# Two decoder layers on one Trainium2 core: the attention maxima's split moves from GpSimd to VectorE, a weight split moves two steps later, and the first loads are queued one by one

## The chip, the cores and the metric

The kernel runs on one core of one Trainium2 chip. The core's engines are TensorE (PE in the profile; its weight loads are shown apart, as PEld), VectorE (DVE), ScalarE (ACT), GpSimd (POOL) and SyncE (SP), which issues nearly all of the DMAs. Each engine works through its own list of instructions in order; what one engine must have from another is waited for on semaphores. The metric is the time of one execution on the device in microseconds (us), lower is better.

## The reference

x has 8 batches of 512 tokens by 512; the context has 8 batches of 77 rows by 384. Two layers follow each other. Cut to what matters:

```python
def L0(x, y):                                  # cross attention, feed-forward
    q = layernorm(x) @ Wq;  k, v = split(layernorm(y) @ Wkv)       # 16 heads of 32
    x = x + softmax(q @ k.T * 32**-0.5) @ v @ Wproj + bproj
    return x + gelu(layernorm(x) @ W1 + b1) @ W2 + b2              # 512 -> 2048 -> 512

def L1(x, context):                            # self attention, cross attention, feed-forward
    h = layernorm(x)
    x = x + mha(h, h)                          # 16 heads of 32, 512 keys
    x = x + mha(layernorm(x), context)         # 16 heads of 32, 77 keys
    return x + gelu(layernorm(x) @ w1.T + b1) @ w2.T + b2

return L1(L0(x, ctx), ctx)                     # all in float32
```

## The kernel before

**Number format.** Every matrix product is made from operands split in two: a high half, the value rounded to the fp32r format that TensorE reads, and a low half, the value minus its high half. Each product is then three matmuls (high by high, low by high, high by low). So each tensor that goes into a product needs two instructions, a copy that rounds (names ending in `h`, or the first half of a tile) and a subtraction (names ending in `l`, or the second half).

**Stages.** Keys and values of the context for both layers (tiles `kv_*`), L0's cross attention, L0's feed-forward, L1's self attention (`L1sa_*`), L1's cross attention, L1's feed-forward. Stages overlap a little at their seams: the first pieces of the next one are done within the last batch of the one before. The order of work on each engine is written out by hand, step by step; the scheduling is the order of the instructions in each engine's program.

**Self attention.** A step n is half of a head: 32 steps per batch, 256 in all, about 3.4 us each; head h has steps 2h and 2h + 1, n % 32 is the place of a step in its batch. In step n PE makes the scores of step n + 8 (`scores`, L1044), of which only the row maxima are wanted; they lie in one PSUM tile, so each scores instruction waits until the maximum of the step before has been taken (`e_mx`). DVE takes that maximum (`maximum`, L1225, into `nmax`, negated). Once both steps of a head are done, the head's four columns of negative maxima are split into `mm` (four high columns, four low ones). This is `m_split`, on POOL: a copy L1324 and a subtraction L1326, at odd n for the head (n + 7) // 2, that is the head whose second maximum DVE takes in this very step n. PE transposes `mm` (`m_transposed`, L1066, reported as `L1sa_o<-ident,L1sa_mm`) at even n, in the step after; the transposed maxima go by DMA into the operand `stack_q`, so that the second scores product (`scores_T`, keys on the partitions, two steps ahead) comes out with the maximum subtracted. ACT exponentiates it (`E`, L1151), ACT or POOL rounds it (`Eh`), POOL (even steps) or DVE (odd steps; all of the last 12) subtracts (`El`, L1317 and L1233), and PE multiplies by the values (`PV`). Once in four heads, a group, the sums are put in place by DMA, then at n % 8 == 1 POOL adds two parts (`o_sum`, L1339) and DVE inverts the row sums in two pieces of 1.68 us each (`o_inverse`, L1239, the second one written at the head of the next step), POOL scales at n % 8 == 2 (`o_scaled`), and ACT and DVE split the transposed result (`oTh`, `oTl` L127).

DVE's program for a step is: the second half of `o_inverse`, the output units' sums, `maximum(n + 8)`, `o_lo` (`oTl`), `e_lo(n + 1)` (`El`, even n), the first half of `o_inverse`, the low halves of q, k and v. POOL's is: `o_scaled`, `e_hi(n + 1)`, `o_sum`, `e_lo(n + 1)` (odd n), `m_split` (odd n), then the placing of values.

**Weights of self attention.** Eight chunks of 512 KB (`raw0` to `raw7`) are loaded by SP during the last batch (number 7) of L0's feed-forward, chunk i once PE has finished the second product of that batch's step i. That feed-forward has 16 steps j per batch; ACT's program in a step is the gelu of step j (L328), its rounding (L340), and in the last batch, where j is in `SA_WEIGHTS`, the rounding of one chunk (`weights_hi`, L168), which waits for the chunk's load. DVE subtracts (`weights_lo`) in the same step. In the steps of `SA_FIRST_TILES` self attention's first input tiles are transposed by PE and split.

**The kernel's start.** SP issues the context in two halves and then the four weights of keys and values (768 KB each), all without a wait between them; PE transposes the context, ACT and DVE split it (`kv_cTh`, `kv_cTl`), ACT and DVE split the first weight, and the products begin.

Of the kernel before, what the change touches and what calls it, by code (L numbers as in the profile page):

```python
# [13 lines left out]
ALU = mybir.AluOpType  # L14
# [9 lines left out]
TT = S // P  # L24
# [80 lines left out]
def f32(ap):  # L105
    return ap.bitcast(F32)
# [549 lines left out]
SA_FIRST = [("q", 0), ("k", 0), ("V", 0)]  # L656
SA_EARLY = [("q", 1), ("k", 1), ("V", 1), ("V", 2), ("V", 3)]

SA_WEIGHTS = (5, 6, 7, 8, 9, 10, 11, 12)
SA_FIRST_TILES = (8, 9, 11, 12)  # L660

SA_EMITTED = (1, 2, 3, 4)
# [15 lines left out]
def self_attention(nc, ph, block, cst, ff, h_in, x_biased, x_out, wq, bq, wk, bk, wv, bv, wo):  # L678
# [10 lines left out]
    nmax = ph.sb("nmax", [P, 2, TT])  # L689
    mm = ph.sb("mm", [P, 2, 2 * TT], F32R)  # L690
# [43 lines left out]
    for b in range(1, B):  # L734
        for t, half in enumerate(SA_T_HALVES):
            kind, ahead, i, _ = halves[half][-1]
            n = b - 1 + ahead
# [144 lines left out]
    def o_lo(dve, g):  # L882
        dve.wait_ge(e_oh.sem, e_oh.no(g))
        add_lo(nc, oTl[:, g % G, :], oTh[:, g % G, :], onorm[:, :], None).then_inc(e_ol.sem, e_ol.unit)
# [46 lines left out]
    def main(ca):  # L931
# [286 lines left out]
        @block.vector  # L1218
        def _(dve):
            def maximum(n):  # L1220
                h = n // 2
                dve.wait_ge(e_s.sem, e_s.no(n))
                if h >= 2:
                    dve.wait_ge(e_mm.sem, e_mm.at(h - 2, 1))
                nc.vector.reduce_max(nmax[:, h % 2, 2 * (n % 2):2 * (n % 2) + 2], s_bank[:, :, :], AX.X, negate=True)\  # L1225
                    .then_inc(e_mx.sem, e_mx.unit)

            def e_lo(n):
                by = EH_BY[n]
                dve.wait_ge(e_eh[by].sem, e_eh[by].no(kth(EH_BY, n)))  # L1230
                if n >= 2:
                    dve.wait_ge(e_pv.sem, e_pv.no(n - 2))
                nc.vector.tensor_tensor(El[:, n % 2, :], E[:, n % 3, :], f32(Eh[:, n % 2, :]), ALU.subtract)\  # L1233
                    .then_inc(e_el["dve"].sem, 1)

            def o_inverse(g, half):
                dve.wait_ge(e_oln.sem, e_oln.no(4 * g + 3))
                cols = slice(half * S // 2, (half + 1) * S // 2)
                nc.vector.reciprocal(OLN[:, 2, cols], OLN[:, 2, cols]).then_inc(e_ri.sem, e_ri.unit)  # L1239

            def finish(kind, b, i):
                bank = pj[no[kind, b, i] % 2]
                if kind == "V":
                    dve.wait_ge(e_v.sem, e_v.no(b * TT + i))
                    add_lo(nc, V[:, i, 1, :], V[:, i, 0, :], bank[:, :], None).then_inc(e_vl.sem, e_vl.unit)
                elif kind == "O":
                    dve.wait_ge(rx_full[i % 2].sem, rx_full[i % 2].no((b * TT + i) // 2))
                    dve.wait_ge(e_unit.sem, done(kind, b, i))
                    nc.vector.tensor_tensor(rx[:, i % 2, :], bank[:, :], rx[:, i % 2, :], ALU.add)\
                        .then_inc(e_res.sem, e_res.unit)  # L1250
                else:
                    dve.wait_ge(e_qkh.sem, e_qkh.no(qk_no(b, i, kind)))
                    add_lo(nc, parts[kind][:, 1, :], parts[kind][:, 0, :], bank[:, :],
                           (bqs if kind == "q" else bk)[:, i:i + 1]).then_inc(e_qkl.sem, e_qkl.unit)

            for kind, i in SA_FIRST:
                if kind == "q" and i == 0:
                    dve.wait_ge(e_bqs.sem, e_bqs.no(0))
                finish(kind, 0, i)
                if kind == "k":  # L1260
                    ff.h_stats(dve, B - 1)
            for b in range(B):
                for n in steps_of(b):
                    s = n % STEPS
                    if n % 8 == 2 and n >= 10:
                        o_inverse((n - 10) // 8, 1)
                    for u in evacs[n]:
                        if u[0] == "O":
                            finish(*u)
                    if n + LEAD_S < PAIRS:  # L1270
                        maximum(n + LEAD_S)
                    for g in range(GROUPS):
                        if n == 8 * g + (17 if g % G == 0 else 11):
                            o_lo(dve, g)
                    if 0 <= n + 1 < PAIRS and EL_BY[n + 1] == "dve":
                        e_lo(n + 1)
                    if n % 8 == 1 and n >= 9:
                        o_inverse((n - 9) // 8, 0)
                    for u in evacs[n]:
                        if u[0] != "O":  # L1280
                            finish(*u)
                    for t in range(TT):
                        if n == SA_EMITTED[t] - 1 - LEAD_S:
                            ff.h_norm(dve, B - 1, t)
                    if n == -2:
                        ff.emitted(dve, B - 1)
                    for t, half in enumerate(SA_T_HALVES):
                        if half // 2 + half % 2 == n % STEPS and n >= 0 and b + 1 < B:
                            h_lo(dve, b + 1, t)
                    if b == B - 1 and s in CA_AHEAD.stats:  # L1290
                        ca.statistics(dve, CA_AHEAD.stats.index(s))
                    if b == B - 1 and s in CA_AHEAD.norms:
                        ca.normalise(dve, 0, CA_AHEAD.norms.index(s))
                    if b == B - 1 and s - 1 in CA_AHEAD.transposes:
                        ca.hi(dve, 0, CA_AHEAD.transposes.index(s - 1))
                    if b == B - 1 and s in CA_AHEAD.weights:
                        ca.weights_lo(dve, CA_AHEAD.weights.index(s))
            o_inverse(GROUPS - 1, 0)
            o_inverse(GROUPS - 1, 1)
            ca.first_low(dve)  # L1300

        @block.gpsimd
        def _(pool):
# [8 lines left out]
            def e_lo(n):  # L1312
                by = EH_BY[n]
                pool.wait_ge(e_eh[by].sem, e_eh[by].no(kth(EH_BY, n)))
                if n >= 2:
                    pool.wait_ge(e_pv.sem, e_pv.no(n - 2))
                nc.gpsimd.tensor_tensor(El[:, n % 2, :], E[:, n % 3, :], f32(Eh[:, n % 2, :]), ALU.subtract)\  # L1317
                    .then_inc(e_el["pool"].sem, 1)

            def m_split(h):  # L1320
                pool.wait_ge(e_mx.sem, e_mx.no(2 * h + 1))
                if h >= 2:
                    pool.wait_ge(e_mt.sem, e_mt.no(h - 2))
                nc.gpsimd.tensor_copy(mm[:, h % 2, 0:TT], nmax[:, h % 2, :]).then_inc(e_mm.sem, 1)  # L1324
                pool.wait_ge(e_mm.sem, e_mm.at(h, 0))
                nc.gpsimd.tensor_tensor(mm[:, h % 2, TT:2 * TT], nmax[:, h % 2, :], f32(mm[:, h % 2, 0:TT]),  # L1326
                                        ALU.subtract).then_inc(e_mm.sem, 1)

            def place_v(b, j, tiles=slice(0, TT)):
                h = b * H + j  # L1330
# [30 lines left out]
            for b in range(B):  # L1361
                for n in steps_of(b):
# [6 lines left out]
                        o_sum((n - 9) // 8)  # L1369
                    if 0 <= n + 1 < PAIRS and EL_BY[n + 1] == "pool":  # L1370
                        e_lo(n + 1)
                    if n % 2 and 0 <= n + 7 < PAIRS:
                        m_split((n + 7) // 2)
                    for t in range(TT):
                        if n == SA_EMITTED[t] - LEAD_S:
                            ff.h_out(pool, B - 1, t)
# [47 lines left out]
def context_kv(nc, ph, block, cst, ctx_in, layers):  # L1424
# [61 lines left out]
    def main(ca):  # L1486
# [14 lines left out]
        def _(sp):  # L1501
            for i in range(2):
                half = slice(i * B // 2, (i + 1) * B // 2)
                sp.dma_start(x[:, half, :], ctx_in[half].rearrange("b l d -> l b d")).then_inc(e_x[i].sem, e_x[i].unit)
            load_weights(sp, wt, 0, 2 * NL)
            for kind, layer, i in own:
                if kind == "T":
                    continue
# [1029 lines left out]
```

## Time and profile before

| | |
|---|---|
| three runs | 3221.64, 3225.45, 3225.96 us; median 3225.45 |
| profiled execution, its own time | 3222.38 us |
| its span in the trace | 3220.6 us |
| PE busy | 97% of the span (granted clock 0.99 on average) |
| DVE, ACT, POOL busy | 56%, 49%, 41% |
| self attention's maxima, L1225 | 256 of 1213 ns on DVE |
| self attention's `El` | 122 of 2459 ns on POOL, 134 of 1320 ns on DVE |

The time of an execution is a little longer than the span, which goes from its first instruction to its last. Busy time is the time in which an engine worked on an instruction; waiting is not in it. PE is the engine with nearly all of the span; the other three have idle time, but not evenly over the stages.

### The profile page before, as it was taken

The numbers are of one execution on the slowest core, as the hardware profiler recorded it, in microseconds if no ns is written. First come the engines' busy times: TensorE is split into PE (matmuls) and PEld (weight loads), VectorE is DVE, ScalarE is ACT, GpSimd is POOL, SyncE is SP. The second block draws the span as 40 slices with busy tenths as digits, with TensorE's granted clock in tenths as the row PEclk, the third lists the DMA queues.
The fourth block names the chain that finished last, engine by engine and source line by source line (L and its number), as shares of the span: only waits on it lengthen the run. The fifth ranks groups of instructions, "written<-read, shape, count | busy, mean of one in ns | idle before, by whom it ended". The sixth has DMA issues, their size and how long they took to land.

```text
span 3220.6 us, 41879 instructions
## 1 busy us (share of the span) xinstructions
PE 3127.2 (97%) x14480; PEld 2489.7 (77%) x14480; DVE 1815.1 (56%) x2854; ACT 1574.4 (49%) x2984; POOL 1312.7 (41%) x1357
## 2 busy tenths in 40 slices
PE   8899999999999988999999999889999999999999
PEld 6688878888888876777777777568887888888887
DVE  5888864233332237888788888868887422222221
ACT  4666653222222236777777777756666422222222
POOL 1545531323333316666666766635545111111110
PEclk9999999999999999999999999989999999999999
DMA  6323232111111124344344434432222311111110
GB/s 213 91 74 89 84 112 89 46 40 53 53 53 53 61 97 112 96 122 129 107 107 124 121 99 120 109 99 79 84 78 78 124 38 40 40 40 40 40 40 13
DMA packets 215056, 264.33 MB, mean 82 GB/s; under 512 B 78470, under 2 KB 100590, under 8 KB 214846
## 3 DMA queue, kind: packets, MB, share of 16 engines
q1 hardware_dynamic: 214334, 260.87, 27.4%
q8 instruction: 116, 1.90, 0.2%
q10 hardware_dynamic: 512, 0.79, 0.1%
q14 instruction: 94, 0.77, 0.1%
HBM read 125.12 MB, written 60.42 MB: 58 GB/s over the span
## 4 chain that ended last, share of the span: by engine, by line
PE 84%; DVE 6%; issue 3%; SPq 2%; ACT 2%; DMA 2%; POOL 1%; ACTq 0%; DVEq 0%; POOLq 0%
PE L1sa_o L1089 5%; PE L1ff_f L114 4%; PE L1ff_f L116 4%; PE L1ff_f L115 4%; PE L1ff_acc L116 4%; PE L0ff_acc L114 4%; PE L1ff_acc L114 4%; PE L1ff_acc L115 4%; PE L0ff_f L114 4%; PE L0ff_acc L116 4%; PE L0ff_acc L115 4%; PE L0ff_f L115 4%; PE L0ff_f L116 4%; PE L1sa_pj L114 3%; PE L1sa_s L1044 3%
## 5 line engine op out<-in xcount | busy, mean ns | idle before, releaser
L1225 DVE TENSOR_REDUCE L1sa_nmax<-L1sa_s 128x2 f32<-128x1024 f32 x256 | 310.4, 1213 | 121.0 <-PE L1sa_s L1044 120.3
L354 DVE TENSOR_TENSOR L1ff_gl<-L1ff_gf,L1ff_gh 128x512 fp32r<-128x512 f32 x128 | 96.2, 752 | 467.5 <-ACT L1ff_gh L340 467.5
L1317 POOL TENSOR_TENSOR L1sa_El<-L1sa_E,L1sa_Eh 128x1024 fp32r<-128x1024 f32 x122 | 300.0, 2459 | 119.1 <-ACT L1sa_Eh L1144 119.1
L354 DVE TENSOR_TENSOR L0ff_gl<-L0ff_gf,L0ff_gh 128x512 fp32r<-128x512 f32 x128 | 96.2, 751 | 415.8 <-ACT L0ff_gh L340 415.7
L328 ACT ACTIVATE L1ff_gf<-L1ff_f,cols 128x512 f32<-128x512 f32 x128 | 88.3, 690 | 451.6 <-PE L1ff_f L116 451.6
L328 ACT ACTIVATE L0ff_gf<-L0ff_f,cols 128x512 f32<-128x512 f32 x128 | 88.3, 690 | 432.6 <-PE L0ff_f L116 432.6
L1151 ACT ACTIVATE L1sa_E<-L1sa_st 128x1024 f32<-128x1024 f32 x256 | 258.8, 1011 | 5.6 <-PE L1sa_st L1056 5.6
L114 PE MATMUL L0ff_acc<-L0ff_Wh,L0ff_gh 128*128 128x512 f32 x512 | 200.3, 391 | 6.8 <-DVE L0ff_gl L354 6.8
L1144 ACT ACTIVATE L1sa_Eh<-L1sa_E 128x1024 fp32r<-128x1024 f32 x196 | 204.7, 1045 | 0.1
L114 PE MATMUL L0ff_f<-L0ca_hTh,L0ff_Wh 128*128 128x512 f32 x512 | 202.8, 396 | 0.0
L114 PE MATMUL L1ff_f<-L0ca_hTh,L1ff_Wh 128*128 128x512 f32 x512 | 202.1, 395 | 0.0
L116 PE MATMUL L0ff_acc<-L0ff_Wl,L0ff_gh 128*128 128x512 f32 x512 | 200.3, 391 | 0.0
L115 PE MATMUL L0ff_acc<-L0ff_Wh,L0ff_gl 128*128 128x512 f32 x512 | 200.1, 391 | 0.0
L115 PE MATMUL L0ff_f<-L0ca_hTh,L0ff_Wl 128*128 128x512 f32 x512 | 199.5, 390 | 0.0
L116 PE MATMUL L0ff_f<-L0ca_hTl,L0ff_Wh 128*128 128x512 f32 x512 | 199.5, 390 | 0.0
L115 PE MATMUL L1ff_f<-L0ca_hTh,L1ff_Wl 128*128 128x512 f32 x512 | 199.4, 389 | 0.0
L116 PE MATMUL L1ff_f<-L0ca_hTl,L1ff_Wh 128*128 128x512 f32 x512 | 199.4, 389 | 0.0
L116 PE MATMUL L1ff_acc<-L1ff_Wl,L1ff_gh 128*128 128x512 f32 x512 | 199.3, 389 | 0.0
L114 PE MATMUL L1ff_acc<-L1ff_Wh,L1ff_gh 128*128 128x512 f32 x512 | 199.2, 389 | 0.0
L115 PE MATMUL L1ff_acc<-L1ff_Wh,L1ff_gl 128*128 128x512 f32 x512 | 199.2, 389 | 0.0
L1233 DVE TENSOR_TENSOR L1sa_El<-L1sa_E,L1sa_Eh 128x1024 fp32r<-128x1024 f32 x134 | 176.8, 1320 | 12.4 <-POOL L1sa_Eh L1310 7.1
L1044 PE MATMUL L1sa_s<-L1sa_stack_k,L1sa_stack_q 96*128 96x512 f32 x512 | 164.4, 402 | 13.1 <-DVE L1sa_nmax L1225 7.5
(310 smaller groups left out, 8478.3 us busy)
## 6 DMA issues: line engine op xcount, KB each, us to landing
L1sa_OLN<-L1sa_osb SPq DMA_DIRECT2D x127, 192.0 KB, 2.7
L1sa_stack_q<-L1sa_parts_q SPq DMA_DIRECT2D x128, 128.0 KB, 2.6
L1sa_stack_k<-L1sa_parts_k SPq DMA_DIRECT2D x124, 128.0 KB, 2.6
L0ff_xs<-x SPq DMA_DIRECT2D x60, 256.0 KB, 3.7
L1ff_xs<-x SPq DMA_DIRECT2D x60, 256.0 KB, 3.9
L0ca_stage<-in_x SPq DMA_DIRECT2D x32, 256.0 KB, 2.8
x<-L0ca_stage SPq DMA_DIRECT2D x32, 256.0 KB, 2.0
L0ff_stage<-in_L_w SPq DMA_DIRECT2D x32, 256.0 KB, 3.1
```

The source lines that it names most:

```text
L114: nc.tensor.matmul(out, wh, xh, start=first, stop=False)
L115: nc.tensor.matmul(out, wl, xh, start=False, stop=False)
L116: return nc.tensor.matmul(out, wh, xl, start=False, stop=last)
L328: nc.scalar.activation(gf[:, j % 2, :], f1_bank[j % 2][:, :], ACT.Gelu, bias=b1[:, j:j + 1])\
L354: nc.vector.tensor_tensor(gl[:, j % 2, :], gf[:, j % 2, :], f32(gh[:, j % 2, :]), ALU.subtract)\
L1044: last = nc.tensor.matmul(s_bank[:, i, :], stack["q"][0:KD, slot, qt * P:(qt + 1) * P], stack["k"][0:KD, slot, :], start=True, stop=True)
L1089: last = nc.tensor.matmul(o_bank[h % 2][0:KD, :], flat(Vst[:, kt, h % VS, :, :]), (El if low else Eh)[:, n % 2, i * S:(i + 1) * S], start= ...
L1144: nc.scalar.activation(Eh[:, n % 2, :], E[:, n % 3, :], ACT.Copy).then_inc(e_eh["act"].sem, 1)
L1151: nc.scalar.activation(E[:, n % 3, :], flat(st_bank[:, :, :]), ACT.Exp).then_inc(e_ex.sem, e_ex.unit)
L1225: nc.vector.reduce_max(nmax[:, h % 2, 2 * (n % 2):2 * (n % 2) + 2], s_bank[:, :, :], AX.X, negate=True)\
L1233: nc.vector.tensor_tensor(El[:, n % 2, :], E[:, n % 3, :], f32(Eh[:, n % 2, :]), ALU.subtract)\
L1317: nc.gpsimd.tensor_tensor(El[:, n % 2, :], E[:, n % 3, :], f32(Eh[:, n % 2, :]), ALU.subtract)\
```

## The change

Three edits. First, the two instructions that split a head's maxima leave POOL's program and enter DVE's: the copy (`m_hi`) behind the maximum and `oTl`, ahead of `El`; the subtraction (`m_lo`) behind the place of `El`, ahead of the first half of `o_inverse`; at odd n, for the same head as before. What they wait for stays the same: the copy waits for both maxima of the head and for the transposition two heads before, the subtraction for the copy. Second, the steps of the last feed-forward batch in which self attention's eight weight chunks are split go from 5 to 12 to 7 to 14, on ACT and DVE; their loads stay where they were. Third, SP issues the first of the four weights of keys and values at once, then waits for the second half of the context, issues the second weight, waits for the first to have landed, issues the third, waits for the second, and so on.

```diff
--- before.py
+++ after.py
@@ -656,7 +656,7 @@
 SA_FIRST = [("q", 0), ("k", 0), ("V", 0)]
 SA_EARLY = [("q", 1), ("k", 1), ("V", 1), ("V", 2), ("V", 3)]
 
-SA_WEIGHTS = (5, 6, 7, 8, 9, 10, 11, 12)
+SA_WEIGHTS = (7, 8, 9, 10, 11, 12, 13, 14)
 SA_FIRST_TILES = (8, 9, 11, 12)
 
 SA_EMITTED = (1, 2, 3, 4)
@@ -1225,6 +1225,17 @@
                 nc.vector.reduce_max(nmax[:, h % 2, 2 * (n % 2):2 * (n % 2) + 2], s_bank[:, :, :], AX.X, negate=True)\
                     .then_inc(e_mx.sem, e_mx.unit)
 
+            def m_hi(h):
+                dve.wait_ge(e_mx.sem, e_mx.no(2 * h + 1))
+                if h >= 2:
+                    dve.wait_ge(e_mt.sem, e_mt.no(h - 2))
+                nc.vector.tensor_copy(mm[:, h % 2, 0:TT], nmax[:, h % 2, :]).then_inc(e_mm.sem, 1)
+
+            def m_lo(h):
+                dve.wait_ge(e_mm.sem, e_mm.at(h, 0))
+                nc.vector.tensor_tensor(mm[:, h % 2, TT:2 * TT], nmax[:, h % 2, :], f32(mm[:, h % 2, 0:TT]),
+                                        ALU.subtract).then_inc(e_mm.sem, 1)
+
             def e_lo(n):
                 by = EH_BY[n]
                 dve.wait_ge(e_eh[by].sem, e_eh[by].no(kth(EH_BY, n)))
@@ -1272,8 +1283,12 @@
                     for g in range(GROUPS):
                         if n == 8 * g + (17 if g % G == 0 else 11):
                             o_lo(dve, g)
+                    if n % 2 and 0 <= n + 7 < PAIRS:
+                        m_hi((n + 7) // 2)
                     if 0 <= n + 1 < PAIRS and EL_BY[n + 1] == "dve":
                         e_lo(n + 1)
+                    if n % 2 and 0 <= n + 7 < PAIRS:
+                        m_lo((n + 7) // 2)
                     if n % 8 == 1 and n >= 9:
                         o_inverse((n - 9) // 8, 0)
                     for u in evacs[n]:
@@ -1317,15 +1332,6 @@
                 nc.gpsimd.tensor_tensor(El[:, n % 2, :], E[:, n % 3, :], f32(Eh[:, n % 2, :]), ALU.subtract)\
                     .then_inc(e_el["pool"].sem, 1)
 
-            def m_split(h):
-                pool.wait_ge(e_mx.sem, e_mx.no(2 * h + 1))
-                if h >= 2:
-                    pool.wait_ge(e_mt.sem, e_mt.no(h - 2))
-                nc.gpsimd.tensor_copy(mm[:, h % 2, 0:TT], nmax[:, h % 2, :]).then_inc(e_mm.sem, 1)
-                pool.wait_ge(e_mm.sem, e_mm.at(h, 0))
-                nc.gpsimd.tensor_tensor(mm[:, h % 2, TT:2 * TT], nmax[:, h % 2, :], f32(mm[:, h % 2, 0:TT]),
-                                        ALU.subtract).then_inc(e_mm.sem, 1)
-
             def place_v(b, j, tiles=slice(0, TT)):
                 h = b * H + j
                 pool.wait_ge(e_vl.sem, e_vl.no(b * TT + tiles.stop - 1))
@@ -1369,8 +1375,6 @@
                         o_sum((n - 9) // 8)
                     if 0 <= n + 1 < PAIRS and EL_BY[n + 1] == "pool":
                         e_lo(n + 1)
-                    if n % 2 and 0 <= n + 7 < PAIRS:
-                        m_split((n + 7) // 2)
                     for t in range(TT):
                         if n == SA_EMITTED[t] - LEAD_S:
                             ff.h_out(pool, B - 1, t)
@@ -1502,7 +1506,11 @@
             for i in range(2):
                 half = slice(i * B // 2, (i + 1) * B // 2)
                 sp.dma_start(x[:, half, :], ctx_in[half].rearrange("b l d -> l b d")).then_inc(e_x[i].sem, e_x[i].unit)
-            load_weights(sp, wt, 0, 2 * NL)
+            load_weights(sp, wt, 0, 1)
+            sp.wait_ge(e_x[1].sem, e_x[1].no(0))
+            for i in range(1, 2 * NL):
+                load_weights(sp, wt, i, i + 1)
+                sp.wait_ge(wt.full[i - 1].sem, wt.full[i - 1].no(0))
             for kind, layer, i in own:
                 if kind == "T":
                     continue
```

## Rows read from the trace of the kernel before

**Rows 1.** Waits of TensorE over the whole span: us in total, times, longest us.

```profile
PE L1sa_o L1066 <- POOL L1sa_mm L1326: 14.2, 13, 2.2
```

**Rows 2.** Timeline of ScalarE, end of the first feed-forward: start, us, group, idle before it.

```profile
1109.40 0.69 ACT L328 ACTIVATE L0ff_gf<-L0ff_f,cols 128x512 f32<-128x512 f32 x1 [4.08 <-PE L0ff_f L116]
...
1114.84 0.69 ACT L328 ACTIVATE L0ff_gf<-L0ff_f,cols 128x512 f32<-128x512 f32 x1 [4.08 <-PE L0ff_f L116]
...
1129.36 1.06 ACT L168 ACTIVATE L1sa_wqh<-L1sa_raw 128x1024 fp32r<-128x1024 f32 x1 [13.16 <-DMA L1sa_raw<-in_L_sa_wq]
...
1140.88 0.69 ACT L328 ACTIVATE L0ff_gf<-L0ff_f,cols 128x512 f32<-128x512 f32 x1 [6.10 <-PE L0ff_f L116]
```

**Rows 3.** Timeline of ScalarE at the kernel's start.

```profile
8.51 2.22 ACT L121 ACTIVATE kv_cTh<-kv_bank 128x308 fp32r<-128x308 f32 x6
10.62 1.48 ACT L168 ACTIVATE kv_wkh<-kv_stage 128x1536 fp32r<-128x1536 f32 x1
```

**Rows 4.** Timeline of VectorE in the second cross attention: a small instruction behind its producer.

```profile
2300.90 0.47 DVE L2272 TENSOR_REDUCE L1ca_rsum<-L1ca_Pr 128x4 f32<-128x308 f32 x1
2301.40 0.18 DVE L2280 RECIPROCAL L1ca_rinv<-L1ca_rsum 128x4 f32<-128x4 f32 x1
```

**Rows 5.** Timeline of VectorE around step 113.

```profile
1614.82 1.32 DVE L127 TENSOR_TENSOR L1sa_oTl<-L1sa_onorm,L1sa_oTh 128x512 fp32r<-128x512 f32 x1
1616.06 3.35 DVE L1239 RECIPROCAL L1sa_OLN<-L1sa_OLN 128x256 f32<-128x256 f32 x2
1619.34 1.15 DVE L1225 TENSOR_REDUCE L1sa_nmax<-L1sa_s 128x2 f32<-128x1024 f32 x1
```

**Rows 6.** Timeline of GpSimd around step 113.

```profile
1615.55 2.84 POOL L1317 TENSOR_TENSOR L1sa_El<-L1sa_E,L1sa_Eh 128x1024 fp32r<-128x1024 f32 x1
```

**Rows 7.** Timeline of TensorE around step 113.

```profile
1618.86 0.27 PE L1066 MATMUL L1sa_o<-ident,L1sa_mm 128*8 128x128 f32 x1 [1.01 <-POOL L1sa_mm L1326]
...
1620.60 0.68 PE L1044 MATMUL L1sa_s<-L1sa_stack_k,L1sa_stack_q 96*128 96x512 f32 x2
```

**Rows 8.** Timeline of VectorE around step 121.

```profile
1641.16 1.23 DVE L1225 TENSOR_REDUCE L1sa_nmax<-L1sa_s 128x2 f32<-128x1024 f32 x1 [0.41 <-PE L1sa_s L1044]
...
1645.58 1.16 DVE L1225 TENSOR_REDUCE L1sa_nmax<-L1sa_s 128x2 f32<-128x1024 f32 x1
```

**Rows 9.** Timeline of GpSimd around step 121.

```profile
1641.72 2.39 POOL L1317 TENSOR_TENSOR L1sa_El<-L1sa_E,L1sa_Eh 128x1024 fp32r<-128x1024 f32 x1
```

**Rows 10.** Timeline of TensorE around step 121.

```profile
1647.11 0.63 PE L1044 MATMUL L1sa_s<-L1sa_stack_k,L1sa_stack_q 96*128 96x512 f32 x2
```

**Rows 11.** Timeline of VectorE, steps 128 to 133.

```profile
1667.70 1.22 DVE L1225 TENSOR_REDUCE L1sa_nmax<-L1sa_s 128x2 f32<-128x1024 f32 x1 [0.41 <-PE L1sa_s L1044]
1668.85 3.35 DVE L1239 RECIPROCAL L1sa_OLN<-L1sa_OLN 128x256 f32<-128x256 f32 x2
1672.12 1.16 DVE L1225 TENSOR_REDUCE L1sa_nmax<-L1sa_s 128x2 f32<-128x1024 f32 x1
...
1676.58 1.54 DVE L127 TENSOR_TENSOR L1sa_oTl<-L1sa_onorm,L1sa_oTh 128x512 fp32r<-128x512 f32 x1
```

**Rows 12.** Timeline of GpSimd, steps 128 to 133.

```profile
1668.04 1.30 POOL L1339 TENSOR_TENSOR L1sa_OLN<-L1sa_OLN 128x512 f32<-128x512 f32 x1
1669.28 2.42 POOL L1317 TENSOR_TENSOR L1sa_El<-L1sa_E,L1sa_Eh 128x1024 fp32r<-128x1024 f32 x1
...
1675.16 2.40 POOL L1317 TENSOR_TENSOR L1sa_El<-L1sa_E,L1sa_Eh 128x1024 fp32r<-128x1024 f32 x1
1677.51 0.65 POOL L1324 CAST L1sa_mm<-L1sa_nmax 128x4 fp32r<-128x4 f32 x1
```

**Rows 13.** Timeline of TensorE, step 131.

```profile
1673.90 0.63 PE L1044 MATMUL L1sa_s<-L1sa_stack_k,L1sa_stack_q 96*128 96x512 f32 x2
```

**Rows 14.** Timeline of TensorE near the end of self attention.

```profile
2059.81 0.38 PE L1066 MATMUL L1sa_o<-ident,L1sa_mm 128*8 128x128 f32 x1 [1.84 <-POOL L1sa_mm L1326]
```

**Rows 15.** Busy time by stretch: PE, PEld, DVE, ACT, POOL; granted clock; DMA share, GB/s.

```profile
2060.00:2063.00 3.00, 3.00 (x11) 2.35 (x11) 3.00 (x4) 2.75 (x5) 1.28 (x1) 0.50 0.00 0
```

## The prediction

> **What bounds the kernel now.** I read the page first: TensorE (PE) is busy for 97% of the span, so an edit elsewhere pays only where PE waits, and costs only where it makes PE wait. The second view is therefore PE's waits by releaser [rows 1]. It has one entry for the maxima's halves (`mm`, made by POOL): 14.2 us in 13 waits. That is all that a faster maker of `mm` could return. The other views are timelines, engine by engine, of the stretches that the three edits touch: ACT in the last batch of the first feed-forward, where the reader is to see a long wait for a DMA [rows 2], and at the kernel's start, where there is none [rows 3]; a small DVE instruction behind its producer, for the price of the new ones [rows 4]; self attention around three of its steps, to be read across engines: what DVE does behind a maximum, what POOL does meanwhile, and how long after the next maximum PE's scores begin [rows 5 to 13]; and the clock behind a long wait of PE [rows 14, 15].
>
> **The weights' split, two steps later.** At step 5 of the last batch, behind the gelu begun at 1114.84, ACT finds the first weight chunk not landed and waits 13.16 us for its DMA; the later steps' gelus queue behind it [rows 2]. Undisturbed gelus begin 1114.84 - 1109.40 = 5.44 us apart. Three steps on from 1114.84 is 1131.16; that gelu ran at 1140.88. Loss: 1140.88 - 1131.16 = 9.72 us, and it is PE's, whose next products need the gelus. Moved to step 7, the split is asked for after the gelu due at 1114.84 + 2 x 5.44 = 1125.72, so near 1127; the chunk is there at 1129.36. ACT waits 2.3 us, inside the 4.08 us that it stands idle per step anyway, and with the 1.06 us of the split it is free at 1130.4, before the gelu due at 1131.16. The loads' places on SP's queue don't move; DVE's half of the split moves along and lies behind ACT's. The last chunk is split at step 14, before self attention's first use of it. Bounds: 0 (the loads land later by as much as the steps come sooner) to -9.7; I take **-9.7**, because the landing follows from SP's issue, ahead of the stall.
>
> **The first loads, one by one.** Six copies run back to back on ACT from 8.51 to 10.73, and the first weight's split begins at 10.62 behind the last, with no wait for a load [rows 3]. The first weight is still issued straight behind the two halves of x; only the other three come later. Their cover is what runs before their splits. A gain could come only from x landing sooner without three loads beside it. From a half microsecond gained to as much lost: I take **0**.
>
> **The maxima's split, POOL to DVE.** Removed from POOL: two tiny instructions for each of 128 heads; added to DVE: the same two, dependent, at every odd step, ahead of what DVE does after its maximum. *If nothing holds them*, each costs what a small instruction behind its producer costs: the 0.47 us reduction began at 2300.90, and the 0.18 us reciprocal of its result at 2301.40, 0.03 after its end [rows 4]. A pair: 2 x (0.18 + 0.03) = 0.42 us. That is the bound from below.
>
> *Does something hold them?* DVE's `oTl` at 1676.58 took 1.54 us and ended at 1678.12 [rows 11], 0.56 after POOL's subtraction `El`, which ran from 1675.16 to 1677.56; POOL's next, a copy of 128x4, took 0.65 beside it [rows 12]. The `oTl` at 1614.82 ended at 1616.14, 0.59 after POOL changed to its next `El` at 1615.55, and that `El` took 2.84 instead of 2.40 [rows 5, 6, 12]. I read this as: the two engines' instructions exclude each other, whichever is under way first. But the two reciprocals and the maxima take the same time (3.35, 1.15 to 1.23) wherever they stand, most of them beside `El` [rows 5, 6, 8, 9, 11, 12]. So DVE instructions with two operands in SBUF stand until POOL's instruction ends; the others don't. The new subtraction has two SBUF operands; the new copy goes from SBUF to SBUF, which no row shows on DVE beside POOL, and I take it to wait too, because POOL's own copy was held. At odd steps POOL's `El` begins just before DVE's maximum ends [rows 8, 9]: a pair costs at most 2.4 + 0.2 us beside `El`, and beside `o_sum` and `El` together more, below. I take the bound from above, since the rows nearest in kind (`oTl`) are held.
>
> The Trainium skill, GPSIMD Engine Reference, Key points, says that GpSimd shares its SBUF interfaces with VectorE and that contention meets DVE instructions with two SBUF inputs or in a two-port mode. The trace agrees for `oTl`, 0.56 us behind POOL's end [rows 11, 12]. By this rule the subtraction is held, and 30 pairs come to the sum below; by the small instruction's row alone they would come to 30 x 0.42 = 12.6 us at most.
>
> *Where is it on the path?* Most odd steps leave DVE room, because they lack what the 30 costly ones have. At 30 places (step 1 of each eight, from step 9) DVE runs two reciprocals, 3.35 us, behind the pair, then the next maximum, for which PE's next scores wait. Four kinds by place in a batch:
> - Step 113 (8 places, place 17). `El` runs 1615.55 to 1618.39 [rows 6]; the reciprocals, begun at 1616.06, would begin at 1618.39 + 0.21 = 1618.60, 2.54 later. The next maximum ended at 1619.34 + 1.15 = 1620.49, PE's scores began at 1620.60 [rows 5, 7]: slack 0.11. Loss 2.43 each, 19.4 us.
> - Step 121 (7 places). The maximum runs from 1641.16, the reciprocals follow 1.15 later (as at step 129 [rows 11]), at 1642.31; `El` ends at 1644.11 [rows 9]; delay 1.80 + 0.21 = 2.01. Slack 1647.11 - (1645.58 + 1.16) = 0.37 [rows 8, 10]. Loss 1.64, 11.5 us.
> - Step 129 (7 places). POOL's `o_sum` ends at 1669.34, `El` at 1671.70 [rows 12]. The copy is let in between them, the subtraction waits for the second: 1671.70 + 0.20 - 1668.85 = 3.05 [rows 11]. Slack 1673.90 - (1672.12 + 1.16) = 0.62 [rows 11, 13]. Loss 2.43, 17.0 us.
> - Place 9 (8 places) is like one or the other of the last two: mean 2.04, 16.3 us.
>
> Sum **+64.2**. The other odd steps I cost at nothing: what covers them is the 3.35 us of reciprocals that they don't have; without that cover each would lose as much as step 121. PE's own wait for `mm` returns little: the wait shown is 1.01 us at 1618.86 [rows 7], and with it gone PE meets the late maximum 0.11 us on; POOL's copy too stood behind its `El`, so the pair comes only 0.1 to 0.2 us sooner. 13 x 0.15: **-2**.
>
> The clock: after PE's wait of 1.84 us before 2059.81 the granted clock was 0.50, the 1.2 GHz level, from 2060 to 2063 with PE busy throughout [rows 14, 15]. That costs half of 3 us, 1.5 us. The 23 losses above 1.8 us would cost 34.5 if each did this and 0 if none; I take half, **+17**.
>
> **Sum** against the profiled execution's own 3222.38 us: -9.7 + 0 + 64.2 - 2 + 17 = +69.5, 3291.9. That execution lies 3.07 below the median of the runs shown, 3225.45; so **3295**.
>
> **Rivals.**
> 1. *Only the subtraction waits.* The copy then runs beside `El`. At step 129 both get in around POOL's change of instruction at 1669.34: delay about 0.7, loss 0.1 instead of 2.43, 7 x 2.3 = 16 us less; half of place 9 likewise, 9 less; and 11 clock losses of 0.75 less, 8. 3295 - 33 = 3262. For it: only two-operand instructions are seen held. Against it: POOL's copy, one operand, took 0.65 beside DVE's `oTl` [rows 11, 12].
> 2. *Nothing waits.* Pairs of 0.42 against slacks of 0.11 and 0.37 (taking half of place 9 with each): 8 x 0.31 + 11 x 0.05 = 3.0. 3222.38 - 9.7 + 3.0 + 3.07 = 3219. For it: reductions run free beside POOL. Against it: `oTl`.
> 3. *A gain: DVE delivers `mm` at once.* Place: PE's 13 waits for `mm`. Price: all 14.2 us return [rows 1] beside the 9.7: 3225.45 - 23.9 = 3201.6. It decides if the pair fits in the slacks, or the schedule shifts so that POOL's `El` no longer covers it. Against it: the maximum 0.11 us behind the wait [rows 5, 7]. The Trainium skill, GPSIMD Engine Reference, Engine selection, would have it so: elementwise work on a tile belongs on VectorE, GpSimd being about twice as slow on two inputs. The trace agrees on size (mean `El` 2.46 us on POOL, 1.32 on DVE, table of the profile before); the copy and subtraction here are so small that their place decides.
> 4. *The weights' move gains nothing* (loads late again): +9.7, 3305, inside the forecast's own range.
>
> **How the numbers follow.** The forecast (both wait) has 0.58: 3295. Its own range is 3270 to 3322: without the clock term (-17) and with half of place 9 (-8) below, with all of the clock (+17) and no gain from the weights (+9.7) above. Rival 1 has 0.12, rival 2 0.16, rival 3 0.14; rival 4 lies within the forecast. The range 3215 to 3340 goes beyond 3322 by a tenth of the other 98 odd steps at 2 us; it leaves out rival 3 and a little on both sides. 0.2% is 6.45 us, about what a measurement here can tell from none: faster below 3219. Rival 3 is faster, rival 2 lies on the bound and is halved: 0.22 faster, 0.08 same; forecast and rival 1 are slower, 0.70.
>
> **What would show it.** Right: on DVE's timeline the pair takes over 1 us beside POOL's `El` and ends with it; reciprocals at step 113 begin 2.5 us behind the maximum; PE's waits for `nmax` grow from a few to 30 of about 2 us, those for `mm` vanish; ACT's wait for the raw weights shrinks from 13.16 to about 2. Wrong: small instructions of 0.2 us beside `El`, maxima on time, or PE's pieces covering the late maximum.

## The result

| | us | ratio to before |
|---|---|---|
| before, median of 6 runs | 3223.36 (3220.8 to 3225.96) | |
| changed, median of 6 runs | 3306.2 (3303.57 to 3308.04) | 1.0251 [1.0241, 1.0261] |

The changed kernel is 2.5% slower, 11 us above the 3295 of the prediction and inside its range. The profiled execution took 3308.04 us, its span is 3306.2 us.

TensorE's waits after the change, as in [rows 1] (us in total, times, longest). `mm` is now VectorE's; its line answers to the one of [rows 1].

```profile
PE L1sa_s L1044 <- DVE L1sa_nmax L1225: 66.2, 41, 3.0
PE L1sa_o L1066 <- DVE L1sa_mm L1236: 10.5, 20, 1.3
```

The waits for the maxima (`nmax`) are the new ones; before, their line was:

```profile
PE L1sa_s L1044 <- DVE L1sa_nmax L1225: 7.5, 10, 1.9
```

Those for `mm` fell only from 14.2 to 10.5 us.

Step 113 after the change, on VectorE (it answers to [rows 5]), then on GpSimd ([rows 6]), then TensorE's scores of this step and of steps 121, 129 and 137 ([rows 7, 10, 13]; in brackets the idle time before and what ended it):

```profile
1650.41 2.36 DVE L1232 CAST L1sa_mm<-L1sa_nmax 128x4 fp32r<-128x4 f32 x1
1652.81 0.16 DVE L1236 TENSOR_TENSOR L1sa_mm<-L1sa_nmax,L1sa_mm 128x4 fp32r<-128x4 f32 x1
1652.89 3.36 DVE L1250 RECIPROCAL L1sa_OLN<-L1sa_OLN 128x256 f32<-128x256 f32 x2
1656.16 1.16 DVE L1225 TENSOR_REDUCE L1sa_nmax<-L1sa_s 128x2 f32<-128x1024 f32 x1
```

```profile
1649.90 2.85 POOL L1332 TENSOR_TENSOR L1sa_El<-L1sa_E,L1sa_Eh 128x1024 fp32r<-128x1024 f32 x1
```

```profile
1657.38 0.73 PE L1044 MATMUL L1sa_s<-L1sa_stack_k,L1sa_stack_q 96*128 96x512 f32 x2 [2.45 <-DVE L1sa_nmax L1225]
...
1686.85 0.73 PE L1044 MATMUL L1sa_s<-L1sa_stack_k,L1sa_stack_q 96*128 96x512 f32 x2 [1.21 <-DVE L1sa_nmax L1225]
...
1716.22 1.09 PE L1044 MATMUL L1sa_s<-L1sa_stack_k,L1sa_stack_q 96*128 96x512 f32 x2 [2.32 <-DVE L1sa_nmax L1225]
...
1746.12 0.73 PE L1044 MATMUL L1sa_s<-L1sa_stack_k,L1sa_stack_q 96*128 96x512 f32 x2 [1.66 <-DVE L1sa_nmax L1225]
```

The copy (CAST) runs 2.36 us and ends at 1652.77, GpSimd's `El` at 1652.75. The subtraction behind it takes 0.16: GpSimd begins nothing more until 1656.38. Only then come the two reciprocals and the maximum, and TensorE has waited 2.45 us for it. The prediction had 2.43 for this place; for the other three kinds it had 1.64, 2.43 and 2.04, and the waits are 1.21, 2.32 and 1.66. Step 129 shows the other case, VectorE first, then GpSimd's `El`; the copy gets in at 1709.06, and the subtraction ends with `El`, at 1711.82 against 1711.80:

```profile
1709.06 0.41 DVE L1232 CAST L1sa_mm<-L1sa_nmax 128x4 fp32r<-128x4 f32 x1
1709.50 2.32 DVE L1236 TENSOR_TENSOR L1sa_mm<-L1sa_nmax,L1sa_mm 128x4 fp32r<-128x4 f32 x1
```

```profile
1709.38 2.42 POOL L1332 TENSOR_TENSOR L1sa_El<-L1sa_E,L1sa_Eh 128x1024 fp32r<-128x1024 f32 x1
```

The two new instructions by groups (busy us, mean ns; the copy, then the subtraction):

```profile
L1232 DVE CAST L1sa_mm<-L1sa_nmax 128x4 fp32r<-128x4 f32 x128 | 117.8, 920 | 3.4
...
L1236 DVE TENSOR_TENSOR L1sa_mm<-L1sa_nmax,L1sa_mm 128x4 fp32r<-128x4 f32 x128 | 65.6, 512 | 4.3
```

Their shortest took 0.16 us; the copy's mean is 0.92, the subtraction's 0.51. Of the 256, 176 took over 0.3 us, and each of these ended within 0.1 us of the end of a GpSimd instruction, 97 of them with `El`, the others with its rounding of `E`, its placing of values or its other work. The copy comes first and does most of the waiting; the subtraction waited in 56 heads, and in all of them GpSimd had begun an instruction after the copy began.

The clock, by stretches (us; busy PE, PEld, DVE, ACT, POOL; granted clock; DMA; GB/s): right behind the wait at step 113, and over all of self attention.

```profile
1658.00:1661.80 3.80, 3.80 (x11) 2.75 (x10) 3.80 (x4) 1.94 (x3) 3.80 (x3) 0.55 0.59 156
1190.00:2165.00 975.00, 889.98 (x3715) 659.71 (x3715) 876.27 (x899) 621.85 (x878) 556.99 (x401) 0.95 0.38 104
```

After the wait the clock is down at 1.2 GHz for most of 3.8 us, as in [rows 15]. Over self attention its mean is 0.95; before it was 0.99. Between the first and the last scores 2 stretches at half speed begin before, 21 after. The time lost at half speed (half its length) went from 5.1 to 43.5 us; 1.7 and 2.5 us of it belong to a stretch that was already under way at the first scores.

The end of the first feed-forward, on ScalarE (it answers to [rows 2]; all of it lies 3.0 us later here). That is no more than scatter: in the ten other profiles with the old loads the gelu of step 5 began between 0.1 us sooner and 3.6 us later than in the kernel before.

```profile
1128.76 0.69 ACT L328 ACTIVATE L0ff_gf<-L0ff_f,cols 128x512 f32<-128x512 f32 x1 [4.09 <-PE L0ff_f L116]
...
1132.39 1.06 ACT L168 ACTIVATE L1sa_wqh<-L1sa_raw 128x1024 fp32r<-128x1024 f32 x1 [2.28 <-DMA L1sa_raw<-in_L_sa_wq]
1134.20 0.69 ACT L328 ACTIVATE L0ff_gf<-L0ff_f,cols 128x512 f32<-128x512 f32 x1 [0.74 <-PE L0ff_f L116]
```

The wait for the raw weights is 2.28 us instead of 13.16, and the next gelu follows 1134.20 - 1128.76 = 5.44 us after the last, undisturbed.

### The profile page after: what moved, and what is told of

The parts are those of the page before. It is cut to its first block, busy times and chain, and to the rows that moved or that the text cites. A ratio compares the mean times of both kernels' runs of the same rounds, so it can differ in the third digit from the quotient of the medians.

```text
span 3306.2 us, 41880 instructions
## 1 busy us (share of the span) xinstructions
PE 3163.6 (96%) x14480; PEld 2512.4 (76%) x14480; DVE 1984.3 (60%) x3110; ACT 1577.0 (48%) x2984; POOL 1271.1 (38%) x1101
## 4 chain that ended last, share of the span: by engine, by line
PE 79%; DVE 11%; issue 4%; SPq 2%; ACT 2%; DMA 2%; POOL 0%; ACTq 0%; DVEq 0%; POOLq 0%
PE L1sa_o L1089 4%; PE L0ff_f L114 4%; PE L1ff_f L114 4%; PE L0ff_f L116 4%; PE L1ff_f L115 4%; PE L0ff_f L115 4%; PE L1ff_f L116 4%; PE L0ff_acc L116 4%; PE L0ff_acc L114 4%; PE L0ff_acc L115 4%; PE L1ff_acc L116 3%; PE L1ff_acc L114 3%; PE L1ff_acc L115 3%; DVE L1sa_nmax L1225 3%; PE L1sa_s L1044 2%
## 5 line engine op out<-in xcount | busy, mean ns | idle before, releaser
L1044 PEld LDWEIGHTS L1sa_s<-L1sa_stack_k,L1sa_stack_q 96*128 96x128 f32 x512 | 94.6, 194 | 112.5 <-DVE L1sa_nmax L1225 85.2
```

Of the source, the lines that this page charges most:

```text
L1044: last = nc.tensor.matmul(s_bank[:, i, :], stack["q"][0:KD, slot, qt * P:(qt + 1) * P], stack["k"][0:KD, slot, :], start=True, stop=True)
```

## The experiments

All times are medians beside runs of the kernel before on the same chip (3223.2 to 3225.0). "Self attention" is the time from its first to its last scores, 876.0 us in the kernel before.

**1. The weights alone.**

```diff
-SA_WEIGHTS = (5, 6, 7, 8, 9, 10, 11, 12)
+SA_WEIGHTS = (7, 8, 9, 10, 11, 12, 13, 14)
```

> The kernel before with only the weights' split two steps later. Theory: this edit alone returns the 9.7 us that ScalarE's wait for the raw weights cost; between the traces of before and after, TensorE's work from that stretch to the first scores of self attention is 10.1 us shorter (first scores 7.0 us sooner although the stretch began 3.0 us later). So about 3213 us, 10 us under the kernel before (0.3%), and self attention as long as before, 876 us from first to last scores. Rival: the move is worth only the 7.0 us by which the first scores came sooner, or part of it is lost again in the first steps of self attention: 3216 to 3220.

3218.23 us, ratio 0.998 [0.9971, 0.9989]: 6.1 us faster, by the interval 3.5 to 9.4; that is the rival's 3216 to 3220 and not the 3213 that I expected. The stretch itself shows more: from one and the same matmul of the last feed-forward batch to the first scores of self attention it took 127.2 to 128.6 us in the eight profiles with the old steps (before and seven experiments), and 118.1 to 118.7 in the five with the new ones. That is 9.3 us between the means, and no profile of the one kind comes near the other. The 3 us between that and the medians are not found: stretches that no edit touches differ by as much from run to run (the first cross attention, from its first scores to its last projection, took 384.7 to 388.1 us).

**2. The loads alone.** (The kernel before with the last hunk of the change.)

> The kernel before with only the first loads put on the queue one by one. Theory: nothing, within 1 us of the kernel before (3222 to 3225); the second half of the context may land up to 0.8 us later, as it did after the change (TensorE's second group of transposes at 9.28 instead of 8.46 us). Rival: the 3.0 us that the changed kernel had lost by the middle of the first feed-forward come from this edit: 3226 or more.

3225.44 us, 1.0004 [0.9995, 1.0013]: no difference that can be told from none; the interval goes from 1.6 us gained to 4.2 lost, so a small loss is not excluded. But the rival's 3.0 us need no such cause, since kernels with the old loads were up to 3.6 us late at the same place. TensorE's first transposes began at 7.27 us in this profile, at 6.38 to 7.52 in those with the loads issued all at once; the landing varies by itself.

**3. The maxima alone.** (The change without the other two edits.)

> The kernel before with only the maxima's split on VectorE. Theory: all of the loss is this edit's, so 93 us more than before (what self attention grew by from its first to its last scores): about 3316 us. Rival: the first steps of self attention suffer in part from the shifted weights; then less, 3306 to 3312.

3312.53 us, 1.0276 [1.0262, 1.029]; self attention 967.1 us, 91.1 longer. That is between the two expectations. So this edit costs 88 us, and the other two give 5.3 of it back in the change (82.8), near the 6.1 of the weights alone.

**4. The same split at the same places, made of reductions.** (Experiment 3 with these edits; cut: `both` is a new tile of 128x2x4x2, and `e_mm` now counts three instructions per head.)

```diff
-                nc.vector.reduce_max(nmax[:, h % 2, 2 * (n % 2):2 * (n % 2) + 2], s_bank[:, :, :], AX.X, negate=True)\
+                nc.vector.reduce_max(both[:, h % 2, 2 * (n % 2):2 * (n % 2) + 2, 0], s_bank[:, :, :], AX.X, negate=True)\
...
-                nc.vector.tensor_copy(mm[:, h % 2, 0:TT], nmax[:, h % 2, :]).then_inc(e_mm.sem, 1)
+                nc.vector.reduce_max(both[:, h % 2, :, 1].bitcast(F32R), both[:, h % 2, :, 0:1], AX.X, negate=True)\
+                    .then_inc(e_mm.sem, 1)
+                nc.vector.reduce_max(mm[:, h % 2, 0:TT], both[:, h % 2, :, 0:1], AX.X).then_inc(e_mm.sem, 1)
...
-                nc.vector.tensor_tensor(mm[:, h % 2, TT:2 * TT], nmax[:, h % 2, :], f32(mm[:, h % 2, 0:TT]),
-                                        ALU.subtract).then_inc(e_mm.sem, 1)
+                with nc.allow_low_precision(reason="the low half is rounded to fp32r"):
+                    nc.vector.reduce_sum(mm[:, h % 2, TT:2 * TT], both[:, h % 2, :, :], AX.X).then_inc(e_mm.sem, 1)
```

> The maxima's split on VectorE at the very same places, but made of reductions alone: a negated maximum over one element gives minus the high half, a maximum over one element the high half, and a sum over two neighbours, the maximum and minus its high half, the low half. Three small instructions instead of two, with the same waits for each other. Theory (copies and two-operand subtractions on VectorE stand until GpSimd's instruction ends, reductions don't): each takes some 0.2 us, 0.63 per head; against the slacks of 0.11, 0.37 and 0.62 us at the 30 places this costs 4 to 8 us, so 3224 to 3232 us, and VectorE's timeline shows none of them over 0.3 us. Rival (the loss comes from more dependent instructions and waits in VectorE's program, whatever their form): three instructions cost at least as much as two, 3316 us or more.

3226.46 us, 1.0007 [0.9998, 1.0016], against 3312.53 with copy and subtraction: 86 of the 88 us are gone, though there is one instruction more. The three instructions by groups, then step 113 on VectorE, then GpSimd's `El` there:

```profile
L1239 DVE TENSOR_REDUCE L1sa_mm<-both 128x4 fp32r<-128x8 f32 x128 | 20.6, 161 | 0.0
...
L1232 DVE TENSOR_REDUCE both<-both 128x4 fp32r<-128x4 f32 x128 | 19.8, 155 | 3.4
...
L1234 DVE TENSOR_REDUCE L1sa_mm<-both 128x4 fp32r<-128x4 f32 x128 | 18.6, 145 | 0.0
```

```profile
1614.73 0.14 DVE L1232 TENSOR_REDUCE both<-both 128x4 fp32r<-128x4 f32 x1
1614.80 0.14 DVE L1234 TENSOR_REDUCE L1sa_mm<-both 128x4 fp32r<-128x4 f32 x1
1614.91 0.16 DVE L1239 TENSOR_REDUCE L1sa_mm<-both 128x4 fp32r<-128x8 f32 x1
1614.99 3.35 DVE L1252 RECIPROCAL L1sa_OLN<-L1sa_OLN 128x256 f32<-128x256 f32 x2
1618.26 1.16 DVE L1225 TENSOR_REDUCE both<-L1sa_s 128x2 f32<-128x1024 f32 x1
```

```profile
1614.21 2.86 POOL L1334 TENSOR_TENSOR L1sa_El<-L1sa_E,L1sa_Eh 128x1024 fp32r<-128x1024 f32 x1
```

`El` runs from 1614.21 to 1617.07, as long as in the changed kernel, and the three reductions pass beside it from 1614.73 to 1615.07. The longest of all 384 took 0.164 us. So it is neither the number of instructions nor their waits for each other, but their form: on VectorE the copy (2.36 us at step 113) and the subtraction (2.32 at step 129) stood until GpSimd's instruction ended, and the reductions did not.

**5 and 6. One useless subtraction, at the 30 places or at the other 98.** The split stays on GpSimd; the second one has the same instruction under the condition `n % 2 and 0 <= n + 7 < PAIRS and not (n % 8 == 1 and n >= 9)`.

```diff
+    if n % 8 == 1 and n >= 9 and n + 7 < PAIRS:
+        dve.wait_ge(e_mx.sem, e_mx.no(n + 8))
+        nc.vector.tensor_tensor(cst.spare[:, (n + 7) // 2 % 2, :], nmax[:, (n + 7) // 2 % 2, :], cst.ident[:, 0:TT], ALU.subtract)
     if n % 8 == 1 and n >= 9:
         o_inverse((n - 9) // 8, 0)
```

> The kernel before (the split stays on GpSimd) with one useless subtraction more on VectorE at the 30 places only: 128x4, two operands in SBUF, into a spare tile, behind the maximum and ahead of the two reciprocals. Theory (it stands until GpSimd's instruction ends, and the reciprocals and the next maximum behind it): about 2.3 us where El is under way (place 17), 1.8 at places 25 and half of 9, and 0.5 where it gets in between o_sum and El; less the slacks of 0.11, 0.37 and 0.62 that is 8 x 2.2 + 7 x 1.5 + 8 x 0.8 = 35 us of waits, and some 0.7 of that again in granted clock (in the changed kernel 38 us of clock went with 55 us of waits): 50 to 60 us, so 3270 to 3285 us. Rival (what costs is the work itself, its 0.2 us and its dependence on the maximum): 30 x 0.2, at most 6 us, 3224 to 3230 us.

> The same useless subtraction at the other 98 odd steps and at none of the 30. Theory (these steps have no reciprocals, so the same hold of about 2 us is covered by time that VectorE has to spare): within 10 us of the kernel before, 3220 to 3234 us, although VectorE's timeline shows most of the 98 held for over a microsecond. Rival (every held instruction is lost time, wherever it stands): 98 x 1.8 = 176 us, 3400 us.

At the 30 places 3269.6 us, 1.0141 [1.0125, 1.0156]; at the 98 others 3226.11 us, 1.0007 [0.9997, 1.0016]. The instruction by groups (busy us, mean ns) and TensorE's waits for the maxima, first for the 30, then for the 98:

```profile
L1279 DVE TENSOR_TENSOR spare<-L1sa_nmax,ident 128x4 f32<-128x4 f32 x30 | 38.9, 1296 | 0.8
```

```profile
PE L1sa_s L1044 <- DVE L1sa_nmax L1225: 40.2, 33, 2.5
```

```profile
L1279 DVE TENSOR_TENSOR spare<-L1sa_nmax,ident 128x4 f32<-128x4 f32 x98 | 61.4, 626 | 2.6
```

```profile
PE L1sa_s L1044 <- DVE L1sa_nmax L1225: 9.8, 12, 2.1
```

At the 0.15 us of the shortest, 30 of them would take 4.5 us and 98 14.7. So the 30 stood for 34 us, TensorE's waits for maxima grew from 7.5 to 40.2, by 33, and the time by 46. The 98 stood for 47 us together, and TensorE's waits grew by 2. The place decides, as predicted. Three misses: I expected most of the 98 to stand over 1 us, and five did, 62 over 0.4. I expected 0.7 of the waits again in clock, and the time lost at half speed grew by 8.5 us only, 0.26 of them. And 3269.6 lies just under the range, with some 3 us of self attention's 45 found neither in TensorE's idle time nor in the clock.

**7. The pair behind the first half of the reciprocals.** (At the 30 places the order is maximum, reciprocal, copy, subtraction.)

> The maxima's split on VectorE as in the change, copy and subtraction, but both of them behind the first half of the reciprocals at the 30 places, so that GpSimd's El runs on beside a reciprocal, which doesn't stand, before the pair has to. Theory: at place 17 El ends 0.65 us behind the first half, the delay is 0.87 instead of 2.54, less the slack of 0.11; at 25 it is 0.33, inside its slack; at place 1 1.37 less 0.62; place 9 between: 8 x 0.76 + 7 x 0.75 + 8 x 0.4 = 14.5 us of waits, little clock, 3235 to 3250 us. Rival (the pair's place among the reciprocals doesn't matter, as both stand ahead of the next maximum): 3300 us or more.

3267.45 us, 1.0135 [1.0122, 1.0149]: half of the loss is gone, so the place among the reciprocals matters; but I expected 3235 to 3250. TensorE's waits:

```profile
PE L1sa_s L1044 <- DVE L1sa_nmax L1225: 24.3, 36, 1.4
PE L1sa_o L1066 <- DVE L1sa_mm L1236: 20.4, 27, 2.0
```

Those for maxima fell from 65.3 us (longest 3.0) to 24.3 (longest 1.4), and of 21 stretches at half speed 3 are left (time lost: 42.7 to 6.9 us, which is the larger part of the gain). At the 30 places the waits are 18.4 us where I expected 14.5, so that part held. What I had left out is the other line: the pair comes later here, and TensorE's waits for `mm` went from 11.0 to 20.4 us. The account isn't closed: self attention is 45 us longer than in the kernel before, of which TensorE's idle time makes 33.5 and the clock 1.8; some 10 us stay open.

**8 to 11. A version to beat both kernels.** First the weights with the reductions; then these two and the inversion's second half behind the next step's maximum; then behind VectorE's `El` too. The inversion's move behind the next maximum, shown here, was also run by itself, with the pair as the change has it.

```diff
-    if n % 8 == 2 and n >= 10:
-        o_inverse((n - 10) // 8, 1)
     for u in evacs[n]:
         if u[0] == "O":
             finish(*u)
     if n + LEAD_S < PAIRS:
         maximum(n + LEAD_S)
+    if n % 8 == 2 and n >= 10:
+        o_inverse((n - 10) // 8, 1)
```

Weights and reductions:

> The weights' split two steps later together with the maxima's split on VectorE as reductions. Theory: the two add, about -6 (what the weights alone measured, with room from -3 to -9) and +2 (what the reductions alone measured): 3217 to 3223 us, no better than the weights alone. Rival (TensorE's waits for the maxima's halves, gone in the kernel of reductions, become a gain once the weights no longer disturb the first steps): 3210 us or less.

3219.92 us, 0.9986 [0.9977, 0.9994]: as expected, no better than the weights alone.

The change's pair, inversion later:

> The maxima's split on VectorE as in the change, and the second half of the row sums' inversion moved behind the next step's maximum instead of ahead of it. Theory (the loss is what the held pair and two reciprocals together overrun the next maximum by): the slack at the 30 places grows by one reciprocal, 1.68 us, so 2.43 us lost becomes 0.75 and 1.64 becomes nothing: 8 x 0.75 + 7 x 0.75 + 8 x 0.4 = 14 us of waits and little clock, so 3238 to 3250 us although the pairs are held as long as before. Rival (the wait only moves on: GpSimd's product and oTl come later, and TensorE waits for those): 3290 us or more.

All three:

> The three things that help, together: the weights' split two steps later, the maxima's split on VectorE as reductions, and the inversion's second half behind the next maximum. Theory: TensorE's waits for the maxima's halves are gone (14.2 us before), its waits for maxima fall back from the 14.7 us that the reductions alone showed to some 5, and the weights give 6 to 10: 3203 to 3212 us. Rival (the inversion's move makes oTl late, for which TensorE waits 5.4 us in the kernel of reductions): 3215 us or more.

All three, still later:

> As the kernel of all three, but the inversion's second half stands one place later still, behind VectorE's El. Theory (in the two kernels with the inversion moved, ScalarE's exponentials came late because VectorE's El stood 1.7 us behind the reciprocal, and the scores on the other side waited for the exponentials, 56 to 68 us): with El first again these waits fall back to the 6 us of the other kernels and the slack before the maximum is kept: 3206 to 3218 us. Rival (the second half comes so late that GpSimd's product and its next El wait): 3230 us or more.

3382.98, 3291.3 and 3303.82 us (1.0493, 1.0207 and 1.0246): all slower, by 68 us and more, so my theory fell in each, and the times are the rivals'. GpSimd's product did come late, as they had it, but it was not `oTl` that TensorE then waited for. The waits for the maxima did get shorter (21.1 us in the first of the three, against 65.3; 14.5 of them at the 30 places, where I expected 14), but another line took their place. TensorE's waits in the first of them, then what ScalarE waited for in each of the three:

```profile
PE L1sa_st L1056 <- ACT L1sa_E L1151: 67.9, 29, 2.9
PE L1sa_s L1044 <- DVE L1sa_nmax L1225: 21.1, 28, 1.4
```

```profile
ACT L1sa_onorm L877 <- POOL L1sa_onorm L1353: 89.8, 23, 4.5
```

```profile
ACT L1sa_onorm L877 <- POOL L1sa_onorm L1355: 58.5, 23, 4.5
```

```profile
ACT L1sa_onorm L877 <- POOL L1sa_onorm L1355: 65.2, 23, 4.8
```

ScalarE adds a bias to GpSimd's product of the inverted sums (`onorm`). Before, that instruction waited 0.4 us once; with the inversion's second half one or two instructions later it waits 23 times, 2.5 to 3.9 us on average, and the exponentials, for which TensorE's second scores wait, stand behind it in ScalarE's program: in each of the three, 24 of TensorE's 29 or 30 waits for the exponentials came within 8 us behind such a wait of ScalarE, and with them over nine tenths of their time. The reason that I gave after the first two (VectorE's `El` standing behind the reciprocal) is refuted by the third, where `El` goes first and the wait for the exponentials is 69.9 us. The first is 92 us slower than the second, which has the weights and the reductions beside; its further waits were not followed up.

The fastest kernel here is the one with the weights' move alone, with weights and reductions together level with it (3218.23 and 3219.92, each beside its own runs of the kernel before).

## Why the prediction was right, point by point

**Direction and size.** 69.5 us forecast, some 83 measured. Between the first and last scores self attention grew by 93.3 us in the profile after. TensorE's idle time in it went from 27.5 to 82.3 us (+54.8), the half-clock loss from 5.1 to 43.5 (+38.3); 0.2 is left over. The total came near partly by luck: the forecast had 7.4 us too much idle time and 21.3 us too little clock, and the two errors partly cancel.

**The pair is held, both of its instructions: right.** The changed kernel's trace shows it (2.36 us for a copy and 2.32 for a subtraction of 128x4, each ending with `El`), and the reductions show that it is their form. Rival 1 (only the subtraction waits) fell: the copy's mean is 0.92 us and 28 of 128 stood over 1 us. Rival 2 (nothing waits) is what the reductions brought about. The Trainium skill, SBUF — State Buffer, Who interferes with whom, says which of the two engines' instructions exclude each other: a copy may run in a two-port mode and then holds the shared pair of ports, or waits for it, for a whole instruction, a two-input operation in SBUF contends with what GpSimd reads, a reduction on trn2 never does. The traces agree on all three: up to 2.38 us, up to 2.32 us, and at most 0.164 us. In which mode the copy ran, no run here shows.

**Where it is on the path: right.** The four rows shown lost 2.45, 1.21, 2.32 and 1.66 us where 2.43, 1.64, 2.43 and 2.04 were forecast; over all 30 places the means of the four kinds are 2.40, 1.24, 2.31 and 1.97, and the sum is 59.9 us where 64.2 was forecast and the kernel before has no wait listed at these places. Everywhere else these waits are 6.3 us, against 7.5 before. So the 30 places hold all of the growth, and the other odd steps cost nothing; experiment 6 shows the same for 47 us of standing. With the return of the waits for `mm` the forecast was 62.2 us, and TensorE's idle time grew by 54.8.

**The waits for `mm` vanish: wrong in what I listed as a sign, right in the sum.** I had them return 2 us; they returned 3.7. Made of a copy and a subtraction, the pair was no earlier on VectorE: `mm` was complete 1.72 us behind its head's second maximum before, on average, and 1.78 after. So rival 3 could not have its 14.2 us. As reductions it was complete 0.67 us behind, and these waits fell to 1.0 us, with nothing gained: the waits for maxima rose from 7.5 to 14.7 us. The Trainium skill, GPSIMD Engine Reference, Engine selection, puts elementwise work on VectorE; that would have been rival 3, and here the place of the work decided, not the speed of the engine.

**The clock: right in kind, too small.** This is the term that was mis-sized: I took half of 34.5 us, 17; it was 38.3. Of the 24 waits of 1.6 us or more in self attention after the change, 21 were followed by a stretch at 1.2 GHz, of the 16 between 0.8 and 1.6 us none; and 19 stretches more cost 37.5 of the 38.3 us, 2.0 each, not 1.5. In this kernel all of the term, not half, was due; experiment 5, with fewer and shorter waits, lost 8.5 us for 33 of waits.

**The weights: right in the stretch.** 9.3 us against 9.7; the wait for the raw weights is 2.28 us, with 2.3 forecast. In the medians it is 6.1 us (3.5 to 9.4), a little less than the 9.7. **The loads:** nothing measurable, as forecast, within an interval wider than the forecast's half microsecond.

## What to carry to other kernels

In this kernel a small instruction cost what it had to wait for, not what it worked: before moving one from GpSimd to VectorE, look at what GpSimd does at that moment, and whether the work can be written in a form that doesn't wait for it (here reductions instead of a copy and a subtraction). Count the loss at the places where the engine has no room, here 30 of 128, and add what TensorE's clock takes after long waits: 0.7 of TensorE's added idle time in the changed kernel, 0.26 in experiment 5, and next to nothing (1.8 us for 33.5) in experiment 7, where the waits were shorter. Before delaying an instruction to make room, ask which engine has one in its queue that waits for the result.

## What the runs showed that I had not expected

The three reductions of experiment 4 begin 0.07 and 0.11 us after one another, though the third reads what the first wrote, and the reciprocals 0.08 us behind; I had taken 0.21 for each from [rows 4]. Of six waits of 2.06 us in experiment 5 three were not followed by a lower clock, while those of 1.64 to 1.69 us in the changed kernel mostly were, and one of 1.28 us in experiment 7 was: the length of the wait alone doesn't decide it, and what else does stays open.
